# A recommendation tower: five table lookups moved ahead, tile 4's products split, and seven unread matmuls before the first transposes

**Trace summary.** One profiled execution on the slowest core, in us unless ns is written; L12 is line 12 of the kernel. 1 busy time (PEld: TensorE's weight loads), 2 busy tenths in 40 slices (PEclk: granted clock), 3 DMA queues, 4 the chain that ended last, 5 costly groups with the idle time before them and its releaser, 6 DMA issues.

```text
span 1220.3 us, 18895 instructions
## 1 busy us (share of the span) xinstructions
PE 1166.2 (96%) x4946; PEld 898.1 (74%) x4946; DVE 1074.5 (88%) x3817; ACT 686.0 (56%) x2157; POOL 898.1 (74%) x926
## 2 busy tenths in 40 slices
PE   3796999999999999999999999999999999999998
PEld 2474777777777777777777677777777777777765
DVE  4374889999999999999999778999999999999966
ACT  3462546666656656666565555666556656656431
POOL 7677898888888888888888676988886455545431
PEclk9897999999999999999999999999999999999998
DMA  5101111111111111111111011111110000000000
GB/s 178 7 3 6 7 8 8 7 7 7 6 6 7 7 7 6 6 7 6 7 6 7 5 7 5 7 6 7 7 6 5 1 1 1 1 1 1 1 1 1
DMA packets 170249, 11.58 MB, mean 9 GB/s; under 512 B 163630, under 2 KB 169262, under 8 KB 170013
## 3 DMA queue, kind: packets, MB, share of 16 engines
q1 hardware_dynamic: 159901, 7.73, 7.4%
q0 software_dynamic: 10240, 2.64, 3.2%
HBM read 7.92 MB, written 0.00 MB: 6 GB/s over the span
## 4 chain that ended last, share of the span: by engine, by line
PE 62%; DVE 12%; ACT 11%; issue 6%; POOL 6%; SPq 1%; DMA 1%; another core or an unknown queue 0%; POOLq 0%; DVEq 0%; ACTq 0%
PE ps L824 17%; PE ps L825 15%; PE ps L828 15%; DVE acc L717 12%; ACT fy L515 8%; POOL looked L403 4%; PE ps L857 3%; PE ps L780 2%; PE ps L793 2%; PE ps L794 2%; PE ps L796 2%; POOL fy L412 1%; ACT ps L536 1%; PE ps L798 1%; ACT zh L535 1%
## 5 line engine op out<-in xcount | busy, mean ns | idle before, releaser
L717 DVE SCALAR_TENSOR_TENSOR acc<-ps,e,acc 128x128 f32<-128x128 f32 x3200 | 850.0, 341 | 84.1 <-PE ps L828 66.7
L824 PE MATMUL ps<-w2h,x1h 128*128 128x512 f32 (+1 forms) x1280 | 525.7, 411 | 29.6 <-ACT fy L515 13.2
L412 POOL TENSOR_TENSOR fy<-fy 128x512 f32<-128x512 f32 (+1 forms) x256 | 403.2, 1575 | 203.3 <-ACT fy L515 194.9
L825 PE MATMUL ps<-w2l,x1h 128*128 128x512 f32 (+1 forms) x1280 | 496.5, 388 | 0.0
L828 PE MATMUL ps<-w2h,x1l 128*128 128x512 f32 (+1 forms) x1280 | 495.4, 387 | 0.4 <-issue 0.4
L515 ACT ACTIVATE fy<-ps,e 128x128 f32<-128x128 f32 x1536 | 415.7, 387 | 88.2 <-PE ps L828 71.6
L403 POOL DMA_INDIRECT looked<-in_table,rows x320 | 312.4, 976 | 58.1 <-POOL fy L412 23.5
L824 PEld LDWEIGHTS ps<-w2h,x1h 128*128 128x128 f32 x1280 | 241.5, 189 | 136.2 <-DVE acc L717 35.9
L828 PEld LDWEIGHTS ps<-w2h,x1l 128*128 128x128 f32 x1280 | 241.1, 188 | 49.7 <-issue 0.9
L825 PEld LDWEIGHTS ps<-w2l,x1h 128*128 128x128 f32 x1280 | 241.5, 189 | 45.5 <-issue 6.4
L535 ACT ACTIVATE zh<-ps 128x512 fp32r<-128x512 f32 x162 | 100.0, 617 | 238.1 <-PE ps L780 207.9
(11 more groups left out here) (81 smaller groups left out, 626.2 us busy)
## 6 DMA issues: line engine op xcount, KB each, us to landing
e<-looked SPq DMA_DIRECT2D x360, 5.0 KB, 1.9
looked<-in_table,rows POOLq DMA_INDIRECT x320
e<-looked SPq DMA_DIRECT2D x120, 4.5 KB, 1.9
w_st<-in_w SPq DMA_DIRECT2D x1, 1728.0 KB
wt_sb<-in_wt SPq DMA_DIRECT2D x2, 512.0 KB
w_st<-in_w SPq DMA_DIRECT2D x1, 768.0 KB
w_sb<-in_w1a SPq DMA_DIRECT2D x1, 448.0 KB, 3.2
w1b_sb<-in_w1b SPq DMA_DIRECT2D x1, 448.0 KB, 4.1
```

Of the source, the lines that this page charges most:

```text
L412: nc.gpsimd.tensor_tensor(out, a, b, ALU.add).then_inc(s_fsum, 1)
L717: nc.vector.scalar_tensor_tensor(acc[:, sub, :] if m < MD - 1 else y, y, emb(p, sub, m), acc[:, sub, :] if m else fsum[:, p % 2, sub, :], ...
L824: nc.tensor.matmul(y, x1h[:, t % 2, at], w2h[:, cols], start=True, stop=False)
L825: nc.tensor.matmul(y, x1h[:, t % 2, at], w2l[:, cols], start=False, stop=False)
```

**Old kernel.**

| what | value |
|---|---|
| measured time, median of 3 (range) | 1215.29 us (1215.28 to 1216.61) |
| the profiled execution's own time; its span | 1222.17 us; 1220.3 us |
| busy in the span: TensorE, VectorE, GpSimd, ScalarE | 96%, 88%, 74%, 56% |
| TensorE busy 80 to 100 / 100 to 130 / 130 to 160 / 160 to 200 us | 19.14 of 20 / 18.83 of 30 / 29.48 of 30 / 39.23 of 40 us |
| granted TensorE clock 50 to 60 / 100 to 130 us / from 130 us | 0.76 / 0.77 / 1.00 |
| layer-2 matmul (128x512), after 110.68 us; from 116.4 us | 0.63 us; 0.40 us long and 0.23 us apart |
| float32 step of layer 1 (L798, two records) | 0.86 us |
| last matmul before the idle of rows 1 ends | 98.7 us |
| fold of layer 1's weights (L863) | 9.71 to 12.49 us |
| tile 1's last lookup lands; ScalarE begins to put tile 1 in place | 34.5 us; 34.78 us |
| GpSimd idle before 107.03 us (for tile 3's rows); before 147.33 us | 4.80 us; 2.04 us |
| first `acc` step with `fsum` in it (L717) | 141.4 us |

**Reference program.**

```python
e = jnp.stack([tbl_f[ids[:, f]] for f in range(39)], axis=1)      # (1024, 39, 16)
def layer(x0, xk, W, b):                                          # W1 (128,39,39), W2 (128,128,39)
    return relu(jnp.einsum('bhd,bmd,shm->bsd', xk, x0, W) + b[None, :, None])
x1 = layer(e, e, W1, b1)
x2 = layer(e, x1, W2, b2)
h = concatenate([x1.sum(-1), x2.sum(-1), dense_ctx], axis=1)      # (1024, 272)
h = relu(h @ W_top1 + b_top1); h = relu(h @ W_top2 + b_top2); y = h @ W_top3
```

**Modification.**

`SOON` goes from 5 to 4, so tile 4 takes the split form, is rounded in pair 3 instead of pair 4, and has its layer 1 at every third slot from slot 46 instead of every second from slot 51. GpSimd issues lookups 31 to 35 ahead of `first_fields(1)`, and each pair's lookups follow on from there. TensorE runs seven float32 matmuls (128 columns of weights, 512 columns each) into a bank that the first expansion overwrites, between the fold and the first transposes; nobody reads them.

```diff
-SOON = 5
+SOON = 4
...
-LOOKUPS_FIRST = 3 * LOOKUPS
+LOOKUPS_FIRST, LOOKUPS_NEXT = 3 * LOOKUPS, 5
 FIRST_TILES = 2
+WARM = 7
...
                 position_sum(0)
+                n = LOOKUPS_FIRST + LOOKUPS_NEXT
+                for k in range(LOOKUPS_FIRST, n):
+                    look_up(k)
                 first_fields(1)
-                n = LOOKUPS_FIRST
                 for p in range(PAIRS):
...
                 mm.then_inc(s_fold, 1)
+                for _ in range(WARM):
+                    nc.tensor.matmul(ps[:, 0, :], ident_sb[:], w1_sb[:, 1:5, :].rearrange("p c s -> p (c s)"), start=True, stop=True)
                 pe.wait_ge(s_selr, 1)
                 turn(0)
```

**Forecast.** TensorE was taken as over 98% busy after 130 us, the change acting before that, with GpSimd's sum of pair 4 capping the gain. 7.3 + 1.0 less half a microsecond gave 1207.5 us, range 1202.5 to 1211.5.

**Effect.** The kernel needs nearly the same time, 0.32% less.

The kernel after takes 1211.40 us (median of 9 runs, 1210.83 to 1212.61) against 1215.29 us (9 runs, 1214.36 to 1216.61) for the kernel before on the same chip: ratio 0.9968, 95% interval 0.9959 to 0.9978. It is 3.9 us faster; 7.8 us were forecast.

What follows compares the result with a forecast made beforehand.

Steps and rivals of the forecast that it cites:

- The lookups go where GpSimd idles 7.06 us: GpSimd ahead of pair 1's fields: five lookups of 1.25 us fit the idle; tile 3's last runs at 79.73, not 92.63.
- The idle of 11.5 us goes, and half-speed matmuls with it: TensorE from 98.7 us: idle for tile 3's rows goes, with some 2.8 us of slow matmuls, about 14 us together.
- the 1 to 2 us that a later idle of GpSimd was to give back: GpSimd a pair later: a 2.04 us idle returns 1 to 2 us; a slow clock may take as much.
- GpSimd's sum of pair 4 cuts the gain: Pair 4's first field on VectorE: GpSimd's sum ends at 133.8 instead of 140.8, so the gain is about 7.3 us.
- Splitting tile 4 brings 1.0 us: Tile 4's split form: 3 x 0.23 us replace 0.86 us six times, 1.0 us less.
- The seven matmuls bring nothing: TensorE's start: they end near 20.4 us and speed tile 0's layer 1; ScalarE still waits until 34.8 us, nothing gained.
- The strongest way to the other side: Seven matmuls at half speed to 24.4 us, tile 4's rows stall ScalarE: 1217 us; chance of slower 0.03.

**Why the gain was half of the predicted one.**

**The main cause.** The five lookups let tile 3's rows arrive before they are wanted, but GpSimd works in one fixed order, and where they were put it had no free stretch. They are done ahead of its work for pairs 1 to 3 and push it back. A second profile of the kernel before, of an execution within 1.5 us of the timed median, shows how little was free: 0.48 us of idle where the lookups went, and 0.48 + 2.00 + 1.19 + 4.62 + 2.24 = 10.5 us in all until the sums of pair 3. Five lookups took 6.0 us of it (56.76 to 62.74 us). In the kernel after 1.43 us of idle was left and the sums of pair 3 started at 100.92 us instead of 103.48, 2.6 us sooner (10.5 less 6.0 less 1.4 is 3.1, less 0.3 us that this execution began later; 0.2 us is unaccounted for). With the five lookups alone the kernel was 3.1 us faster (1212.86 against 1216.0), with everything 3.9 us (1211.40 against 1215.29). In the traces, from GpSimd's first sum to VectorE's first field of pair 8, the kernel before took 159.6 us, with the five lookups alone 156.1, with everything 155.7.

**"The lookups go where GpSimd idles 7.06 us": wrong, and the step that failed.** The prediction placed all five lookups (6.25 us) into that idle, so that nothing behind them would be pushed back. The idle stood in one trace, of an execution 6.9 us above the median of the timed ones, in which four engines waited together near 44 to 48 us; none of the seven other traces has that wait. In the second profile of the kernel before the idle was 0.48 us. So the estimated 7.0 us of advance for the sums of pair 3 was 2.6, and the estimated 7.3 us for VectorE's first field of pair 4 was 2.8 (134.17 to 131.35 us). With 2.8 in its place the forecast's sum, 2.8 + 1.0 less 0.5, is 3.3 us; measured were 3.9. This one term carries the miss.

**"The idle of 11.5 us goes, and half-speed matmuls with it": wrong.** It shrank from 11.31 to 6.75 us. ScalarE no longer waited 14 us for tile 3's rows, but then 7.23 us for tile 3's products, which GpSimd multiplies out at the head of pair 2's work, behind all of pair 1's. The forecast took the rows for the only thing that ScalarE wanted of tile 3, and had GpSimd late for VectorE only. Matmuls after the stall still took 0.79 and 0.63 us, the lower clock. Of the 1 to 2 us that a later idle of GpSimd was to give back nothing is seen: pair 4 took 18.36 us (134.17 to 152.53) in the second profile of the kernel before and 18.32 us after (131.35 to 149.67).

**"GpSimd's sum of pair 4 cuts the gain": right, though hidden in the kernel after.** There the two limits coincide within 0.1 us (the sum ends at 131.24 us, VectorE's last step of pair 3 at 131.11). With the multiplication of tile 3 moved forward, TensorE's 6.75 us of idle went and VectorE was 7.7 us ahead at the end of pair 3, but it waited 6.73 us for the sum of pair 4, and the kernel took 1211.85 us (ratio 0.9963), the same as the kernel after (0.9968) within the noise. With four lookups deferred out of pairs 2 and 3 as well, it took 1207.17 us, ratio 0.9937. With the four deferred but the multiplication left, 1211.33 us, ratio 0.9968. So the cap is GpSimd's queue, at two places: the products of tile 3 and the sum of pair 4.

The Trainium skill says in GPSIMD Engine Reference, section 4.1 Engine selection, that an elementwise operation of two inputs takes GpSimd about twice what it takes VectorE. The traces agree: in the kernel after a 128x512 addition took 1.28 to 1.32 us on GpSimd, and a 128x512 subtraction 0.68 us on VectorE (one of its inputs in PSUM).

**"Splitting tile 4 brings 1.0 us": borne out, but not clear of noise.** Two kernels that differ in it alone took 1212.86 and 1212.0 us on one chip, 0.9 us with overlapping runs. In their traces the stretch from the first field of pair 4 to that of pair 8 was 71.3 us (130.69 to 202.00) and 70.3 us (131.69 to 202.01). But the kernel with the split came to pair 4 1.0 us later: 0.7 us of that is the later start of its execution (GpSimd's first sum at 46.54 us against 45.86), and 0.3 us is tile 4's multiplication, which now stands in GpSimd's queue ahead of the sum of pair 4 (119.73 us). Counted from GpSimd's first sum, the split is worth 0.7 us at pair 8.

**"The seven matmuls bring nothing": right, within the noise.** Without them the ratio was 0.9967 (interval 0.9954 to 0.9979), with them 0.9968. What they bring shows at the start, against the second profile of the kernel before: transposes in 0.72 instead of 1.10 us, layer 2's first matmul at 30.50 instead of 32.59 us. But ScalarE, which puts tile 1 in place before its first fields, starts that at 35.11 us, when tile 1's lookups land. TensorE then stood 4.16 us, against 2.02 us in the kernel without the seven, and was at half speed from the next matmul on (0.77 us), where without the seven it fell to it three matmuls later (0.47, 0.40, 0.41, then 0.60 us).

The Trainium skill, TensorE: Matmul & The Clock Gate, section What's actually happening, has the half rate as the default and activity as what lifts it. By that rule seven filler matmuls speed what follows them, and the trace agrees (transposes in 0.72 instead of 1.10 us); it also shows that the speed is lost again at the idle of 4.16 us (0.77 us for the matmul behind it).

**The strongest way to the other side** (seven matmuls at half speed until 24.4 us, ScalarE waiting for tile 4's rows) didn't come about: they ended at 19.24 us, and tile 4's rows were in time in the kernel after. With the multiplication moved forward ScalarE did wait 3.16 us for them.

**What to carry to other kernels.**

Before work is moved into an idle stretch, see whether the stretch is in more than one execution: a profile 7 us above the timed median deserves a second one before its idle times are spent. Where an in-order engine feeds several others, ask of each stalled consumer all that it takes from that engine in this stretch, and add up the queue: moving a piece forward pushes every other piece back by its length. When one limit has gone and the time stays, look for a second a little behind it, and take both away together before calling either harmless.

**What the runs showed of the hardware.**

The length of an idle of TensorE did not by itself tell its clock. After 3.00 us, in pair 4, with tile 3's multiplication moved and four lookups deferred, the next matmuls were at full rate (0.50 and 0.40 us long). Near 39 us, where shorter idles lay just ahead, 1.71 us in the kernel before was followed by full rate, but 2.36 us (with the lookups alone) by 0.60 and 0.63 us. After 2.49 us there (in the kernel of the 3.00 us) full rate held for two matmuls, and after 2.02 us (without the seven matmuls) for three, before it was 0.59 and 0.60 us. After 3.53 us, near 47 us in the first profile of the kernel before, full rate held for four matmuls before it was 0.60 us. The idles between layer-2 matmuls of 4.06 us and more (4.16, 5.39, 6.75 and 11.31 us among them) were each followed by 0.77 to 0.80 us at once. The granted clock of the stretch with the 6.75 us (90 to 120 us) was 0.89 on the mean, where full rate is 2.4 GHz and the lower level 1.2. Where a stall came down from 5.39 to 3.00 us and ended 2.6 us sooner, the granted clock behind it (132 to 140 us) was 1.00 instead of 0.61, and the next pair's start came 5.1 us sooner.

What the four engines waited for in the first profile of the kernel before, near 44 to 48 us, stays open. The trace calls it remote; none of the other seven traces has it.
